# Self-attention heads: two heads in the two halves of the array's rows, 48-row scores, maxima over 1024 scores

## The diff under test

Each head of a pair now has its own half of the array's rows: head 0 in rows 0 to 48, head 1 in rows 64 to 112. The stacked product has three blocks of 16 rows (high with high, low with high, high with low) where it had four, and one row for the maxima, rounded, where it had two. `score_rows` covers 48 rows without the row of maxima, `score_cols` 49. The order of matmuls puts `score_rows` of one head between `score_cols` of the other. VectorE reduces 1024 scores of a row at once from a double bank, two such double banks taking turns, and stores the negated maximum directly. The maxima are turned in one of these banks, and the outputs in the bank of `pv`, so that the next pair's values wait for the normalised output (`to_done`). The lead of the row maxima is two steps instead of three; six steps of exponentials are kept instead of four. The `values` of the first two steps of a pair are issued together at step 3.

```diff
-    LEAD = 3
-    PB = 4
-    KR = 4 * HD + 2
-    NLD = 16 * 9
+    LEAD = 2
+    PB = 6
+    KS = 3 * HD
+    KR = KS + 1
+    NLD = 16 * 12
+    NU = 2 * NQ
...
-        s1 = c.ps("at_s1", [P, 3, 512])
+        s1 = c.ps("at_s1", [P, 2, 1024])
         s2 = c.ps("at_s2", [P, 3, 512])
         pv = c.ps("at_pv", [P, 512])
-        turned = c.ps("at_turned", [P, 512])
...
+        to = pv[:].rearrange("p (c j d) -> p j c d", c=4, j=4)
...
+        def order(kt):
+            return [(kt, 1, 0), (kt, 1, 1), (kt, 0, 0), (kt, 0, 1)]
...
+                    for h in range(2):
+                        at, r0 = 64 * h, (2 * i + h) * HD
+                        part = [[scr["qk"][br, l, r0:r0 + HD, :] for l in range(2)] for br in range(2)]
+                        for k, l in enumerate((0, 1, 0)):
+                            sp.dma_start(qs[at + k * HD:at + (k + 1) * HD, q].bitcast(F32), part[0][l])                              .then_inc(ld[q], 16)
+                        for k, l in enumerate((0, 0, 1)):
+                            sp.dma_start(ks[at + k * HD:at + (k + 1) * HD, q].bitcast(F32), part[1][l])                              .then_inc(ld[q], 16)
...
+                def score_rows(a, u, kh):
+                    q, n = a % SB, place(a, u)
+                    qt, at = u // 2, 64 * (u % 2)
...
+                    if kh == 0 and n >= 2:
+                        pe.wait_ge(s1_done, n - 1)
+                    mm = pe.matmul(s1[:, n % 2, kh * 512:kh * 512 + 512], qs[at:at + KS, q, qt * P:qt * P + P],
+                                   ks[at:at + KS, q, kh * 512:kh * 512 + 512], start=True, stop=True)
+                    if kh:
+                        mm.then_inc(s1_ready, 1)
+
+                def turn_maxima(a):
+                    n = turned_at(a)
+                    pe.wait_ge(s1_done, place(a, NU - 1) + 1)
+                    pe.wait_ge(s1_done, n - 1)
+                    pe.transpose(s1[0:NU, n % 2, 0:P], nm[:, a % 2], ident[:]).then_inc(s1_ready, 1)
...
+                    pe.matmul(s2[:, n % 3], ks[at:at + KR, q, kt * P:kt * P + P],
+                              qs[at:at + KR, q, qh * 512:qh * 512 + 512], start=True, stop=True).then_inc(s2_ready, 1)
...
                 def values(i, kt):
                     pe.wait_ge(p_ready, 32 * i + 4 * kt + 4)
                     if kt == 0 and i:
-                        pe.wait_ge(out_ready, i)
+                        pe.wait_ge(to_done, i)
...
+                def rows(a, ch, between=()):
+
+                    cols = list(between)
+                    for r in range(2):
+                        for kh in range(2):
+                            if a < NPR:
+                                score_rows(a, 2 * ch + r, kh)
+                            if cols:
+                                score_cols(*cols.pop(0))
+                    if ch == 0 and a:
+                        turn_maxima(a - 1)
...
+                        if kt < 2 and i:
+                            values(i - 1, NQ - 2 + kt)
+                        elif kt == 2 and i:
+                            turn_out(i - 1)
+                        elif kt == 3:
+                            values(i, 0)
+                            values(i, 1)
+                        elif kt > 3:
                             values(i, kt - 2)
...
+                    at = u % 2 * NQ + u // 2
+                    dve.tensor_reduce(nm[:, a % 2, at:at + 1], s1[:, n % 2], AX.X, ALU.max, negate=True)\
+                       .then_inc(s1_done, 1)
...
+                    dve.tensor_copy(nmp[:, a % 2], s1[0:NU, n % 2, 0:P]).then_inc(s1_done, 1)
```

More of the change, by code:

```diff
@@ L354, in self_attention_heads @@
     SB = 3
-    LEAD = 3
-    PB = 4
-    KR = 4 * HD + 2
-    NLD = 16 * 9
+    LEAD = 2
[4 more added lines that the diff above has]
+    NU = 2 * NQ
     with ExitStack() as stack:
         c = Ctx(nc, stack)
-        qs = c.sb("at_qs", [KR, SB, 2, N], F32R)
-        ks = c.sb("at_ks", [KR, SB, 2, N], F32R)
-        zero = c.sb("at_zero", [2, 2, N], F32R)
+        qs = c.sb("at_qs", [P, SB, N], F32R)
+        ks = c.sb("at_ks", [P, SB, N], F32R)
+        ones = c.sb("at_ones", [1, N], F32R)
@@ L364, in self_attention_heads @@
         prob = c.sb("at_prob", [P, PB, 4, 512])
         outT = c.sb("at_outT", [P, 2, 512])
-        mx = c.sb("at_mx", [P, SB, 2 * NQ, 2])
-        nm = c.sb("at_nm", [P, 2 * NQ])
-        nmp = c.sb("at_nmp", [2 * NQ, 2, P], F32R)
+        nm = c.sb("at_nm", [P, 2, NU])
+        nmp = c.sb("at_nmp", [NU, 2, P], F32R)
         rc = c.sb("at_rc", [P, 4, 4, 1])
-        s1 = c.ps("at_s1", [P, 3, 512])
+        s1 = c.ps("at_s1", [P, 2, 1024])
         s2 = c.ps("at_s2", [P, 3, 512])
         pv = c.ps("at_pv", [P, 512])
-        turned = c.ps("at_turned", [P, 512])
@@ L374, in self_attention_heads @@
         ld = c.sems(*[f"b_ld{i}" for i in range(SB)])
         mrow = c.sems(*[f"b_mrow{i}" for i in range(SB)])
-        (s1_ready, s1_done, s2_ready, p_ready, pv_ready, out_ready, to_ready, to_done, nm_ready, tm_ready,
-         nmp_ready, const_ready) = c.sems(
+        s1_ready, s1_done, s2_ready, p_ready, pv_ready, out_ready, to_ready, to_done, const_ready, one_rows = c.sems(
             "b_s1_ready", "b_s1_done", "b_s2_ready", "b_p_ready", "b_pv_ready", "b_out_ready", "b_to_ready",
-            "b_to_done", "b_nm_ready", "b_tm_ready", "b_nmp_ready", "b_const_ready")
+            "b_to_done", "b_const_ready", "b_one_rows")
@@ L380, in self_attention_heads, with first, place, turned_at @@
         V, ATT, ident = glob["V"], glob["ATT"], glob["ident"]
-        to = turned[:].rearrange("p (c j d) -> p j c d", c=4, j=4)
-        tm = turned[0:2 * NQ, 0:P]
+        to = pv[:].rearrange("p (c j d) -> p j c d", c=4, j=4)
+        def first(a):
+            return (NU + 1) * a - 1 if a else 0
+        def place(a, u):
+            return first(a) + u + (1 if a and u >= 2 else 0)
+        def turned_at(a):
+            return first(a + 1) + (2 if a + 1 < NPR else 0)
         def ahead(i, kt):
-            a, ch = i + 1 + (kt + LEAD) // NQ, (kt + LEAD) % NQ
-            return (a, ch) if a < NPR else None
+            return i + 1 + (kt + LEAD) // NQ, (kt + LEAD) % NQ
@@ L394, in load @@
                     q = i % SB
[L395 to L404, removed]
@@ L405, in load @@
-                    if i == 0:
-                        sp.wait_ge(const_ready, 1)
-                    sp.dma_start(qs[4 * HD:KR, q].bitcast(F32), zero[:].bitcast(F32)).then_inc(ld[q], 16)
+                    for h in range(2):
[5 more added lines that the diff above has]
+                            sp.dma_start(ks[at + k * HD:at + (k + 1) * HD, q].bitcast(F32), part[1][l])                              .then_inc(ld[q], 16)
@@ L409, in maxima @@
                 def maxima(i):
                     q = i % SB
[L411 to L414, removed]
+                    sp.wait_ge(s1_done, turned_at(i) + 1)
+                    for h in range(2):
+                        sp.dma_start(qs[64 * h + KS:64 * h + KR, q].bitcast(F32)
+                                     .rearrange("a (q r) -> a q r", r=P), nmp[h * NQ:(h + 1) * NQ, i % 2].bitcast(F32))\
@@ L415, in maxima @@
                           .then_inc(mrow[q], 16)
-                for i in range(SB):
+                load(0)
+                sp.wait_ge(const_ready, 1)
+                for q in range(SB):
+                    for h in range(2):
+                        sp.dma_start(ks[64 * h + KS:64 * h + KR, q].bitcast(F32), ones[:].bitcast(F32))\
+                          .then_inc(one_rows, 16)
+                for i in range(1, SB):
                     load(i)
@@ L427, in _, with score_cols @@
             def _(pe):
[L428 to L442, removed]
+                def score_rows(a, u, kh):
+                    q, n = a % SB, place(a, u)
+                    qt, at = u // 2, 64 * (u % 2)
+                    if u == 0 and kh == 0:
+                        pe.wait_ge(ld[q], NLD * (a // SB + 1))
+                    if kh == 0 and n >= 2:
[9 more added lines that the diff above has]
+                    pe.transpose(s1[0:NU, n % 2, 0:P], nm[:, a % 2], ident[:]).then_inc(s1_ready, 1)
+                def score_cols(i, m, kt, h, qh):
+                    q, n = i % SB, 32 * i + 4 * kt + m
+                    at = 64 * h
+                    if kt == 0 and m == 0:
                         pe.wait_ge(mrow[q], 32 * (i // SB + 1))
@@ L445, in score_cols @@
                         pe.wait_ge(p_ready, n - 2)
[L446 to L454, removed]
+                    pe.matmul(s2[:, n % 3], ks[at:at + KR, q, kt * P:kt * P + P],
+                              qs[at:at + KR, q, qh * 512:qh * 512 + 512], start=True, stop=True).then_inc(s2_ready, 1)
                 def turn_out(i):
                     pe.wait_ge(out_ready, i + 1)
-                    pe.wait_ge(nmp_ready, min(i + 2, NPR))
-                    if i:
-                        pe.wait_ge(to_done, i)
                     for k in range(4):
```

(66 more changed lines are left out.)

## What the kernel has to compute

```python
q = split_heads(_mlp(x, q_w1, q_b1, q_w2, q_b2))   # also k and v
attn = jnp.einsum('bhqd,bhkd->bhqk', q, k) * scale
attn = jax.nn.softmax(attn, axis=-1)
out = jnp.einsum('bhqk,bhkd->bhqd', attn, v)
```

## The kernel as it stood

| what | value |
|---|---|
| time, median of 3 runs | 2298.86 us (2297.5 to 2303.33) |
| the profiled execution's own time | 2307.89 us |
| its span in the trace | 2306.2 us |
| mean granted clock of TensorE | 0.915 |
| PE busy in the span | 1986.9 us (86%) |
| DVE busy | 1361.4 us (59%) |
| ACT busy | 769.6 us (33%) |
| all row maxima (L530), 512 reductions | 320.6 us |
| all exponentials (L515), 512 activations | 268.1 us |
| `score_rows` (L437), 512 matmuls | 220.9 us |
| `score_cols` (L446), 512 matmuls | 222.5 us |
| `values` (L470), 1024 matmul records | 142.1 us |

### One profiled run, no edit

One profiled execution on the slowest core, in us unless ns is written; L12 is line 12 of the kernel. 1 busy time (PEld: TensorE's weight loads), 2 busy tenths in 40 slices (PEclk: granted clock), 3 DMA queues, 4 the chain that ended last, 5 costly groups with the idle time before them and its releaser, 6 DMA issues. The chain is left out here.

```text
span 2306.2 us, 25837 instructions
## 1 busy us (share of the span) xinstructions
PE 1986.9 (86%) x8988; PEld 1390.0 (60%) x8988; DVE 1361.4 (59%) x2221; ACT 769.6 (33%) x1371; POOL 306.3 (13%) x296
## 2 busy tenths in 40 slices
PE   7999989999998549988999927878774986999998
PEld 5888844555553436667777713444443664788786
DVE  5444376888883426655333646878864886454553
ACT  4453315666666022221121104334230231221221
POOL 3001000000000100006300322433430000000000
PEclk9999956999999779987999958989888997999999
DMA  6122142334330120018322220000001342000000
GB/s 202 67 72 74 43 50 34 43 39 53 43 39 8 49 88 0 0 33 297 104 60 60 65 100 1 1 0 0 0 0 57 135 161 59 1 0 9 9 8 12
DMA packets 73156, 119.67 MB, mean 52 GB/s; under 512 B 9083, under 2 KB 55099, under 8 KB 72763
## 3 DMA queue, kind: packets, MB, share of 16 engines
q1 hardware_dynamic: 54363, 82.18, 14.6%
q0 software_dynamic: 13072, 31.00, 4.3%
q10 hardware_dynamic: 5616, 5.11, 0.6%
HBM read 90.32 MB, written 27.43 MB: 51 GB/s over the span
## 5 line engine op out<-in xcount | busy, mean ns | idle before, releaser
L530 DVE TENSOR_REDUCE at_mx<-at_s 128x1 f32<-128x512 f32 x512 | 320.6, 682 | 74.3 <-PE at_s L437 74.2
L515 ACT ACTIVATE at_prob<-at_s 128x512 f32<-128x512 f32 x512 | 268.1, 602 | 168.5 <-PE at_s L446 168.4
L2092 PE MATMUL i_hb<-i_h,mlp_w 128*128 128x512 f32 x1280 | 301.9, 398 | 2.3 <-DVE i_h L2202 2.3
L2092 PEld LDWEIGHTS i_hb<-i_h,mlp_w 128*128 128x128 f32 x1280 | 240.0, 189 | 63.3 <-DVE i_full L2224 5.7
L437 PE MATMUL at_s<-at_ks,at_qs 66*128 66x512 f32 x512 | 220.9, 447 | 13.0 <-DMA at_qs<-at_zero 13.0
L446 PE MATMUL at_s<-at_qs,at_ks 66*128 66x512 f32 x512 | 222.5, 441 | 3.2 <-ACT at_prob L515 3.2
L1765 PE MATMUL g_ch<-g_ws,g_hT 128*128 128x512 f32 (+1 forms) x448 | 194.7, 591 | 11.6 <-ACT g_hT L1808 6.1
L446 PEld LDWEIGHTS at_s<-at_qs,at_ks 66*128 66x128 f32 x512 | 101.5, 200 | 112.4 <-ACT at_prob L515 71.2
L1765 PEld LDWEIGHTS g_ch<-g_ws,g_hT 128*128 128x128 f32 x448 | 85.7, 205 | 123.0 <-issue 95.9
L183 PE MATMUL qkv_hb<-qkv_xs,qkv_w 128*128 128x512 f32 x576 | 136.1, 396 | 14.7 <-DVE qkv_w L256 12.6
L470 PE MATMUL at_pv<-at_prob,V 128*17 128x512 f32 x1024 | 142.1, 630 | 0.0
(11 more groups left out here) (300 smaller groups left out, 3100.4 us busy)
## 6 DMA issues: line engine op xcount, KB each, us to landing
h_share<-in_mlp_shares_dram SPq DMA_DIRECT2D x16, 704.0 KB, 4.0
scr_qk<-qkv_parts SPq DMA_DIRECT2D x16, 512.0 KB, 2.8
at_qs<-scr_qk SPq DMA_DIRECT2D x64, 128.0 KB
at_ks<-scr_qk SPq DMA_DIRECT2D x64, 128.0 KB
f_egu<-in_w_gu_dram SPq DMA_DIRECT2D x8, 704.0 KB, 10.3
qkv_w<-in_w_dram POOLq DMA_DIRECT2D x5, 1024.0 KB, 6.1
X<-in_w_dram SPq DMA_DIRECT2D x5, 1024.0 KB, 6.1
scr_slots_x<-f_zeros SPq DMA_DIRECT2D x39, 128.0 KB, 1.9
```

The costliest lines, as they stand in the source:

```text
L515: act.activation(prob[:, kt % PB, j], s2[:, n % 3], ACT.Exp, scale=float(HD) ** -0.5)\
L530: dve.reduce_max(mx[:, i % SB, u // 2, u % 2:u % 2 + 1], s1[:, n % 3], AX.X).then_inc(s1_done, 1)
L2092: mm = pe.matmul(out, read(lhsT(part)), read(rhs(part)), start=k == 0 and part == 0, stop=k == last and part == 1)
```

## Measured

New time over old: 1.0089, so slower.

The changed kernel takes 2320.27 us (median of 4 runs, 2312.98 to 2324.23), the kernel before 2298.18 us (4 runs). The ratio is 1.0089, with a 95% interval of 1.0059 to 1.012: slower, by 22 us.

What follows compares the result with a forecast made beforehand. TensorE paced the old steps (3.03 us); VectorE would then lead at 2.45, 19.6 us a pair, plus 2.7 and 1.2 for waits: about 23.5. Savings of about 10 us in 15 pairs and 15 at the beginning gave 2274 us, range 2225 to 2325.

Steps and rivals of the forecast that it cites:

- Score matmuls of two halves overlap: Attention stage: consecutive score matmuls in different row halves overlap, eight costing about 1.0 us instead of 1.8, TensorE about 2.1 a step.
- a step was put at 2.45 us: Steady steps: VectorE leads, two reductions of 1024 making about 2.35 us, with handshakes 2.45, or 19.6 us a pair.
- The new waits: Each pair: values wait for the previous outputs' normalising, then two values blocks precede scores; VectorE starves about 2.7 us.
- the normalising, the turned maxima and their later row: Each pair: normalising, turned maxima and their row landing later in a shorter step add about 1.2 us.
- The clock after the wait: Steady pairs: no fall was priced; the clock was given as 0.50 at the beginning and 1.00 later.
- the forecast 23.5 us a pair: Steady stretch: a pair takes about 23.5 us, so 15 steady pairs save about 10 us.
- The start: Beginning, clock at 0.50: overlap counts fully, some ten steps of about 5.6 us become about 4; 15 us counted.
- The forecast's strongest way to be slower: Halves don't overlap: steps stay 3.03 us, waits add about 3 us to each of 15 pairs, about 2340 us.

## Review

### Why the prediction was wrong

The prediction was 2274 us, faster than before; the kernel took 2320.27 us, which lies within the stated 2225 to 2325 but is slower than before. The main cause of the slowdown is one wait: the turned outputs moved into the bank of the value sums, so that the next pair's `values` stand until VectorE has normalised them, and VectorE does that only after two more reductions. TensorE is idle for 2.19 us in the middle of each pair, and the clock usually falls from 2.4 to 1.2 GHz in or after that gap. With nothing changed but VectorE's order, normalising before the two reductions, the kernel took 2258.7 us: the wait and the clock together cost 61.6 us. Without them the change is 1.7% faster than the kernel before.

**Score matmuls of two halves overlap.** Right: they start together. But a step was put at 2.45 us and takes 2.66, which is 1.7 us over the eight steps of a pair. The sum took VectorE for the limit, with two reductions of 2.36 us together and a small allowance for handshakes. The trace shows a longer ring through TensorE and ScalarE: scores, the first exponential (0.61 us later), the fourth score block that waits for the bank which this exponential empties, `values`, and the next scores. That this ring holds the step at 2.66 is read from the trace of the changed kernel; no run took it away. The Trainium skill's page "TensorEngine Tiling (Array Packing)", section "PSUM Bottleneck", warns that tiling speeds up TensorE but not the emptying of PSUM; the 0.45 us for which TensorE waits in such a step until ScalarE has emptied a score bank agree.

**The new waits.** The prediction had `values` wait for the normalised outputs, and its price for that was good: 2.7 us of idle VectorE a pair were forecast, and 2.75 measured. For the normalising, the turned maxima and their later row 1.2 us more were forecast; the step in which the maxima are turned takes 3.32 us instead of 2.66. In all, a pair takes 3.4 us beyond eight ordinary steps (24.71 − 8 × 2.66), where 3.9 were forecast. The 24.71 us are those of the one pair that ran at 2.4 GHz throughout; seven pairs of the kernel with extra matmuls in the wait took 24.68 to 24.71. Before, a pair took 24.64 (the prediction had 24.2): the overlap's gain and the waits cancel. With the normalising moved forward a pair takes 22.45, so the wait alone costs 2.3.

**The clock after the wait.** This is the step that failed. The prediction treated the clock as a matter of the first pairs only, and took a stall to cost its length. Over the 13 pairs from the first to the 14th the mean is 26.60 us, 1.9 more than the 24.71 of a pair at the full clock. That the clock is a cost of its own is shown by eight useless matmuls put into the wait: `values` starts as late as before them, but the granted clock holds at 0.97, and the kernel falls to 2298.55 us, 21.7 less. Together: the forecast 23.5 us a pair, 1.7 for the steps and 1.9 for the clock, less 0.5 for waits set too high, are the measured 26.6. So the clock is the larger of two terms that were missed, and the step that was set too short (1.7) the other: with the clock held, the kernel only drew level with the one before (2298.55 against 2297.15 us).

**The start.** Forecast were 15 us saved in the first pairs, because the overlap would count fully at half clock. The profiled executions show 32 us (first outputs at 354.63 instead of 386.58 us), but the overlap isn't the main reason: with the matmuls reordered so that it is lost, the first outputs came at 358.99. They came early, at 366.52, also in the old kernel that had only the common bank, the later `values` and six steps of exponentials; its clock rose near 340 us, that of the changed kernel near 331, that of the old one near 384 in its profiled execution. So the early rise came with this part of the change, in one profiled execution of each kernel; that the forecast counted a gain here was right by luck, since most of it has another reason. Why the clock rises earlier then stays open. The 32 us may also be more than is usual: the traced execution of the old kernel has a mean clock of 0.915, while nine of its 13 executions beside the experiments list 0.917 to 0.922 and took 2292.83 to 2302.98 us; where their clock rises, no trace shows.

**The forecast's strongest way to be slower**, halves that don't overlap, isn't what happened. With the overlap undone the kernel took 2377.31 us, more than the 2340 that were forecast for that case.

The sum over the stage: 32 us ahead after the first pair, 25 us lost over the next 13 pairs (13 × 1.96), and 13 us lost over the last two, where the clock was 0.73 on average between 700 and 750 us against 0.96 before. The loss in the last two pairs isn't mainly the wait's: with the normalising moved forward they still took 47.8 us, against 35.7 before, and the clock lay at 0.50 from about 668 to 692 us, when no row maxima were left to do; why it fell there was not tested. That leaves 7 us lost at the stage's end in these two executions; the medians differ by 22.

### What to carry to other kernels

When two results come to share a buffer, look at who frees it and what stands ahead of that in the freeing engine's queue: here a 0.7 us step was queued behind 2.4 us of row maxima that could come later, and one swap of two lines was worth 61.6 us. A hole in TensorE's work is to be priced twice, once with its length and once with the steps that follow at the lower clock; in this kernel the second part (1.9 us a pair) was nearly as large as the first (2.3). A faster step gains only down to the next ring of waits through the other engines (here, as read from the trace, 2.66 us where the busiest engine alone gave 2.45), so trace that ring before pricing the gain.

### What the runs showed of the hardware that was not expected

Adding work made the kernel faster: eight matmuls in each gap, 2.12 us together, whose results are never read, took 21.7 us from the time, with the granted clock at 0.97 instead of 0.89 (mean of 400 to 700 us).

A busy TensorE isn't always granted its full clock: in the profiled execution of the kernel before it was busy for all of 320 to 380 us and stayed at 0.50 until about 384. Why is open. It also falls without a long gap: with the normalising moved forward it fell near 668 us, although TensorE's waits since 655 us had been 0.54 us at most.

The overlap of the row halves gains little of a whole step, although the matmuls of a pair start together: 0.23 us of 2.89 at 2.4 GHz, and 0.42 of 4.53 at 1.2 GHz.
